# Head sums of a linear attention: products moving 256 tokens wide against shifted head columns, summed rows turned back by transposes

## The chip, the cores and the metric

One NeuronCore of one Trainium2 chip runs the whole program. The metric is device microseconds of one execution; the profile is of one such execution.

## The reference

Input x is (8, 128, 16, 16) float32: eight images of 256 positions with 128 channels. A convolution-like attention, a linear attention over images and a mixture of experts follow each other:

```python
x = conv_attention(x)                      # per image: softmax(q.T k + mask) over 256 positions, x + gamma * out
t = to_tokens(x)                           # (8, 256, 128)
t = t + linear_attention(layernorm(t))     # L = 8 (images), N = 256 positions, 8 heads of 16
t = t + moe(layernorm(t))                  # 8 experts, top 2, F = 256
```

The part that matters is the linear attention. Its sequence axis is the image index, since the token array is read as (L, N, E) = (8, 256, 128):

```python
q = relu(query @ q_w.T + q_b); k = relu(query @ k_w.T + k_b); v = query @ v_w.T + v_b
q_ = concat([q * sin, q * cos]); k_ = concat([k * sin, k * cos])   # theta = pi/2 * (l + 1) / L
qkv = einsum(q_, cumsum(k_ v));  denom = max(einsum(q_, cumsum(k_)), 1e-6)
attn = (qkv / denom) @ out_w.T + out_b
```

For image i and each earlier or equal image j this needs, per position and head, the score cos(pi/2 (i - j)/8) times the sum over 16 channels of q_i k_j. The denominator is the sum of the scores over j, the output their weighted sum of v_j.

## The kernel before

The work is a software pipeline over eight images. Each engine has its own list of stages; `run_step(step, (stage, lag), ...)` calls each stage for image `step - lag`, in the order written. Engines keep in step by semaphores alone. VectorE's lags are 3 larger than TensorE's for the same piece of work. The order inside a step is therefore fixed on each engine:

- TensorE: lin_proj_qk, lin_proj_v, route_rank, conv_proj_v, lin_out_turn, conv_turn, conv_scores, route_logits, lin_out, lin_turn, conv_out, lin_scores (first share), conv_proj_qk, lin_scores (second share), route_turn.
- ScalarE: route_xT, conv_qk, lin_qk, conv_v, lin_v, lin_aT, conv_pT, lin_xT, route_exp, conv_exp.
- VectorE: among others lin_eps, lin_sum (den), route_eps, lin_floor, route_weights, lin_inverse, lin_norm (xn), lin_weights (sco), route_base (base), lin_products (qk), route_where, lin_values (num), lin_products, conv_max, lin_values, route_slots (slot), route_top, route_norm (xrow), route_index.
- POOL: scatter (four indirect DMAs per image), rstd_lin and rstd_ffn (both written rs).

The linear attention keeps channels on partitions. `qk[:, j, :]` holds the products of this image's q with image j's k, 128 channels by 256 positions; for images from 3 on VectorE makes them in two shares. lin_scores (L655) then sums over the 16 channels of each head by a matmul: the products of 128 positions are the stationary operand and 8 head columns of the constants (ones of a head's channels, times the cosine of the gap i - j) are the moving one. Output is positions by heads, in PSUM bank 6, for each j and each half of the positions: two calls a slab j, 72 in all. A float32 call shows as two records. VectorE reads it twice: lin_sum (L858, den) sums over j, and after a floor and a reciprocal lin_weights (L874, sco) scales it. lin_values (L889, num) multiplies with v, and lin_out_turn (L667) sums over j by accumulating transposes. Bank 6 is written by TensorE again only when sco is done.

The routing of the experts runs in the same steps. rank (L700, L701) feeds base (L982), where, and slot (L997), which releases the scatters (L448) of the rows to memory. After the steps comes a table and then the expert stage: 39 blocks of gathered rows through two matmul stages.

Of the kernel before, what the change touches and what calls it, by code (L numbers as in the profile page):

```python
# [8 lines left out]
ACT = mybir.ActivationFunctionType  # L9
# [6 lines left out]
P = 128  # L16
B = 8
N = 256
T = N // P
# [3 lines left out]
H = 8  # L23
# [21 lines left out]
BANK_SC = 6  # L45
# [6 lines left out]
C_ID = 0  # L52
C_COS = C_ID + P
# [35 lines left out]
def hybrid_block(nc, x_ch, x_tok, w_conv, w_lin, w_router, w13, w2, vecs, bias_rows, cst_f, cst_tri, cst_dest,  # L89
                 out):  # L90
    ctx = ExitStack()
    with ctx:
        def sb(name, shape, dt=F32):
            return ctx.enter_context(nc.sbuf_tensor(name, shape, dt))

        def sem(name):
            return ctx.enter_context(nc.semaphore(name))
# [14 lines left out]
        CF = sb("CF", [P, C_END])  # L112
# [37 lines left out]
        qk = sb("qk", [P, 2, B, N])  # L150
# [2 lines left out]
        dinv = sb("dinv", [P, 2, T * H])  # L153
        sco = sb("sco", [P, 2, B, T * H])
        num = sb("num", [P, 2, B, T * P])
        attT = sb("attT", [P, 2, N])
        t2 = sb("t2", [P, NT, P])

# [47 lines left out]
        bank = lambda n: ps[:, n, :]  # L206
# [8 lines left out]
        ps_qk = bank(BANK_QK).rearrange("p (a n) -> p a n", a=2)  # L215
        ps_v = bank(BANK_V)[:, 0:T * P].rearrange("p (t c) -> p t c", t=T)
        ps_sc = bank(BANK_SC)[:, 0:B * T * H].rearrange("p (j g) -> p j g", j=B)
        ps_aT = bank(BANK_AT)[:, 0:N]
        ps_y = bank(BANK_Y)[:, 0:T * P].rearrange("p (t c) -> p t c", t=T)

# [19 lines left out]
        ld_cst = sem("ld_cst")  # L240
# [26 lines left out]
        lv_done = sem("lv_done")  # L267
        lv_read = sem("lv_read")
        qk_done = sem("qk_done")
        sc_done = sem("sc_done")  # L270
        sco_done = sem("sco_done")
        num_done = sem("num_done")
# [61 lines left out]
        def halves(i):  # L334

            return ((0, i + 1),) if i < SPLIT_FROM else ((0, (i + 1) // 2), ((i + 1) // 2, i + 1))

        def pieces(n):

            return sum(len(halves(i)) for i in range(n))  # L340

        def run_step(step, *stages):

            for stage, lag, *which in stages:
                if 0 <= step - lag < B:
                    stage(step - lag, *which)
# [71 lines left out]
        @block.gpsimd  # L418
        def _(pool):

            pool.memset(pad[:, 0:DEST_COL], 0.0).then_inc(pad_ready, 1)
            pool.memset(pad[:, DEST_COL:ROW].bitcast(I32), SKIP).then_inc(pad_ready, 1)
            pool.wait_ge(ld_dest, 16)
            pool.tensor_copy(xrow[:, :, :, DEST_COL].bitcast(I32).rearrange("p t c -> p (t c)"),
                             DEST[:, :]).then_inc(dest_ready, 1)

            def rstd_lin(i):

                pool.wait_ge(ve1_done, i + 1)
                if i >= 2:  # L430
                    pool.wait_ge(xn_done, 2 * (i - 1))
                pool.tensor_tensor(rs1[:, i % 2, :], ve1[:, i % 2, :], CF[:, C_HALF:C_HALF + T], ALU.pow).then_inc(rs1_done, 1)  # L432

            def rstd_ffn(i):
                pool.wait_ge(ve2_done, i + 1)
                if i >= 2:
                    pool.wait_ge(xrow_done, 2 * (i - 1))
                pool.tensor_tensor(rs2[:, i % 2, :], ve2[:, i % 2, :], CF[:, C_HALF:C_HALF + T], ALU.pow).then_inc(rs2_done, 1)

            def scatter(i, t):  # L440

                pool.wait_ge(slot_done, i + 1)
                pool.wait_ge(w_done, 2 * (i + 1))
                pool.wait_ge(xrow_done, 2 * (i + 1))
                pool.wait_ge(dest_ready, 1)
                for c in range(TOP_K):
                    g = (i * T + t) * TOP_K + c
                    pool.indirect_dma_start(rows_x, bass.IndirectOffsetOnAxis(ap=slot[:, g:g + 1], axis=0),  # L448
                                            xrow[:, i * T + t, c, :], None, bounds_check=DUMMY + P - 1,
                                            oob_is_err=False).then_inc(scattered, 16)  # L450

            for step in range(STEPS):
                run_step(step, (scatter, 9, 0), (scatter, 9, 1), (rstd_lin, 2), (rstd_ffn, 6))


            last_row = pool.to_reg(TOP_K * TOKENS - 1)
            for s in range(BLOCKS):
                n = s % RING
                pool.wait_ge(yb_done, s + 1)
                pool.indirect_dma_start(  # L460
                    rows_y, bass.IndirectOffsetOnAxis(ap=xb[:, n, DEST_COL:ROW].bitcast(I32), axis=0),
                    yb[:, n, :], None, bounds_check=last_row, oob_is_err=False).then_inc(yb_stored[n], 16)

        @block.scalar
        def _(act):
# [51 lines left out]
            def lin_v(i):  # L517
                act.wait_ge(lv_done, i + 1)
                act.activation(vt[:, i, :].rearrange("p (t c) -> p t c", t=T), ps_v, ACT.Copy).then_inc(lv_read, 1)  # L519

            def lin_aT(i):
                act.wait_ge(aT_done, i + 1)
                if i >= 2:
                    act.wait_ge(y_done, i - 1)
                act.activation(attT[:, i % 2, :], ps_aT, ACT.Copy).then_inc(aT_read, 1)
# [11 lines left out]
                act.activation(eg[:, i % 2, :], gap[:, i % 2, :], ACT.Exp).then_inc(eg_done, 1)  # L537

            for step in range(STEPS):
                run_step(step, (route_xT, 8), (conv_qk, 1), (lin_qk, 4), (conv_v, 1), (lin_v, 5), (lin_aT, 6), (conv_pT, 2),  # L540
                         (lin_xT, 3), (route_exp, 8), (conv_exp, 1))


# [23 lines left out]
        def _(pe):  # L567
# [76 lines left out]
            def lin_scores(i, share):  # L644

                if share >= len(halves(i)):
                    return
                first, end = halves(i)[share]
                pe.wait_ge(qk_done, pieces(i) + share + 1)
                if i >= 1:  # L650
                    pe.wait_ge(sco_done, i)
                for j in range(first, end):
                    heads = CF[:, C_COS + (i - j) * H:C_COS + (i - j + 1) * H]
                    for t in range(T):
                        last = pe.matmul(ps_sc[:, j, t * H:(t + 1) * H], qk[:, i % 2, j, t * P:(t + 1) * P], heads,  # L655
                                         start=True, stop=True)
                if end == i + 1:
                    last.then_inc(sc_done, 1)

            def lin_out_turn(i):  # L660

# [40 lines left out]
                last.then_inc(rank_done, 1)  # L702

            for step in range(STEPS):
                run_step(step, (lin_proj_qk, 4), (lin_proj_v, 5), (route_rank, 9), (conv_proj_v, 1), (lin_out_turn, 6),
                         (conv_turn, 2), (conv_scores, 1), (route_logits, 8), (lin_out, 6), (lin_turn, 3), (conv_out, 2),
                         (lin_scores, 4, 0), (conv_proj_qk, 0), (lin_scores, 4, 1), (route_turn, 7))

# [52 lines left out]
        def _(dv):  # L761
# [19 lines left out]
            for n in range(3):  # L781
                last = dv.tensor_copy(BIAS[32 * n:32 * n + 1, :], b_part[n][32 * n:32 * n + 1, :])
# [60 lines left out]
            def lin_products(i, share):  # L843

                if share >= len(halves(i)):
                    return
                first, end = halves(i)[share]
                dv.wait_ge(lqk_read, 2 * (i + 1))
                if i >= 2:
                    dv.wait_ge(sc_done, i - 1)  # L850
                dv.tensor_tensor(qk[:, i % 2, first:end, :], kT[:, first:end, :],  # L851
                                 qT[:, i % 2, :].unsqueeze(1).broadcast_to([P, end - first, N]), ALU.mult)\
                  .then_inc(qk_done, 1)
# [146 lines left out]
            for step in range(STEPS):  # L1000
                run_step(step, (route_mask, 12), (lin_add, 10), (route_hits, 12), (conv_add, 6), (lin_stats, 6),
                         (conv_inverse, 5), (route_stats, 10), (route_sum, 12), (route_seen, 12, 0), (lin_moments, 6),
                         (conv_scale, 5), (route_moments, 10), (route_seen, 12, 1), (lin_eps, 6), (route_first, 12),
                         (lin_sum, 8), (route_eps, 10), (lin_floor, 8), (route_weights, 12),
                         (lin_inverse, 8), (lin_norm, 6), (lin_weights, 8), (route_base, 12), (lin_products, 7, 0),
                         (route_where, 12), (lin_values, 8, 0), (lin_products, 7, 1), (conv_max, 4), (lin_values, 8, 1),
                         (route_slots, 12), (route_top, 11), (route_norm, 10), (route_index, 11))
# [112 lines left out]
```

## Time and profile before

| | us |
|---|---|
| median of 3 runs | 216.99 |
| lowest and highest | 213.37, 217.86 |
| the profiled execution, its time | 216.28 |
| its span, first to last instruction | 214.4 |

| engine | busy us | share of the span |
|---|---|---|
| TensorE matmul | 159.2 | 74% |
| TensorE weight load | 144.6 | 67% |
| VectorE | 130.1 | 61% |
| ScalarE | 68.5 | 32% |
| POOL | 81.4 | 38% |

The mean granted TensorE clock was 0.855 of full speed. The image pipeline takes the time to about 114 us, the table and the last scatters to about 128 us, the expert stage the rest. A record's busy time includes its latency and records overlap, so the cost of one in a stream is the distance between starts, or the time of a merged group by its count. Idle time of an engine that nobody waits for costs nothing.

### The profile page before, as it was taken

The page shows a single profiled execution, that of the slowest core. Times are in us where ns is not written, and L with a number is a line of the kernel's source. Part 1 is how long each engine was busy: PE and PEld are TensorE (multiplying, and loading weights), DVE is VectorE, ACT ScalarE, POOL GpSimd, SP SyncE. Part 2 cuts the span into 40 slices and gives each one's busy share as a digit, 9 for nine tenths or more (in the row PEclk, how much of TensorE's full clock was granted, in tenths as well). Part 3 has the DMA queues.
Part 4 walks back from the last instruction along what each step waited for, and adds up shares of the span by engine and source line. Part 5 has one row for each costly group of instructions (what it writes and reads, how often), then busy time and mean ns, then how long its engine had stood idle before and what let it go on. Part 6 is the DMA issues. An engine that isn't in the chain of part 4 may idle for free.

```text
span 214.4 us, 4203 instructions
## 1 busy us (share of the span) xinstructions
PE 159.2 (74%) x1157; PEld 144.6 (67%) x1157; DVE 130.1 (61%) x519; ACT 68.5 (32%) x202; POOL 81.4 (38%) x94
## 2 busy tenths in 40 slices
PE   0979999999997999939240079998979898985000
PEld 0757899999996999829220059998879888884000
DVE  0646777898995939493763124657465756663154
ACT  2267766554613130110140004333233333340000
POOL 0002110220236260827877500655555555657100
PEclk9999999999997559675755559999999999999655
DMA  5899200000001010101112323222322222110386
GB/s 128 229 276 396 101 2 0 3 0 3 2 12 37 3 50 2 54 12 38 50 51 88 113 62 91 62 74 61 94 63 73 68 79 66 51 46 10 84 260 244
DMA packets 15476, 16.81 MB, mean 78 GB/s; under 512 B 3083, under 2 KB 14032, under 8 KB 15198
## 3 DMA queue, kind: packets, MB, share of 16 engines
q1 hardware_dynamic: 12606, 12.05, 18.9%
q0 software_dynamic: 2272, 4.24, 6.0%
q10 hardware_dynamic: 576, 0.27, 0.5%
q8 instruction: 10, 0.16, 0.3%
q14 instruction: 12, 0.10, 0.2%
HBM read 10.66 MB, written 6.33 MB: 79 GB/s over the span
## 4 chain that ended last, share of the span: by engine, by line
PE 43%; DVE 23%; issue 18%; DMA 5%; POOL 3%; ACT 2%; SPq 2%; another core or an unknown queue 1%; DVEq 1%; POOLq 0%
PE ps L737 12%; PE ps L728 8%; PE ps L655 4%; PE ps L596 3%; DVE yb L1053 3%; DMA y<-rows_y 3%; DVE num L889 2%; PE ps L616 2%; PE ps L747 2%; DVE xrow L921 2%; PE ps L581 2%; DVE qk L851 1%; PE ps L582 1%; POOL rows_y L460 1%
## 5 line engine op out<-in xcount | busy, mean ns | idle before, releaser
L460 POOL DMA_INDIRECT rows_y<-yb,xb x39 | 37.9, 972 | 40.0 <-DVE yb L1053 35.4
L448 POOL DMA_INDIRECT rows_x<-xrow,slot x32 | 31.6, 987 | 27.7 <-DVE slot L997 19.4
L728 PE MATMUL ps<-xbT,WB 128*128 128x128 f32 x312 | 41.2, 275 | 0.2 <-DVE WB L1043 0.2
L728 PEld LDWEIGHTS ps<-xbT,WB 128*128 128x128 f32 x312 | 37.9, 192 | 0.5 <-DVE hid L1036 0.5
L1036 DVE TENSOR_TENSOR hid<-gate,ps 128x256 f32<-128x256 f32 x39 | 16.4, 421 | 25.6 <-issue 12.6
L737 PE MATMUL ps<-W,hid 128*128 x156 | 25.8, 288 | 6.9 <-DVE yb L1053 5.7
L737 PEld LDWEIGHTS ps<-W,hid 128*128 128x128 f32 x156 | 20.4, 191 | 10.4 <-issue 10.4
L552 ACT ACTIVATE xbT<-ps 128x128 f32<-128x128 f32 x39 | 10.8, 277 | 37.1 <-PE ps L719 33.3
L432 POOL TENSOR_TENSOR rs<-ve,CF 128x2 f32<-128x2 f32 x8 | 5.6, 702 | 42.7 <-DVE ve L833 42.7
L558 ACT ACTIVATE gate<-ps 128x256 f32<-128x256 f32 x39 | 15.0, 385 | 20.8 <-PE ps L728 20.0
L655 PEld LDWEIGHTS ps<-CF,qk 128*128 128x128 f32 x144 | 19.7, 219 | 0.1
L655 PE MATMUL ps<-CF,qk 128*128 128x8 f32 x144 | 19.5, 271 | 0.0
L1053 DVE TENSOR_SCALAR yb<-ps,xb 128x128 f32<-128x128 f32 x39 | 13.6, 349 | 5.8 <-PE ps L737 5.5
L1043 DVE COPY WB<-W 128x512 f32 x39 | 16.2, 418 | 1.1 <-issue 1.1
L667 PE MATMUL ps<-CF,num 128*128 128x128 f32 x72 | 13.4, 353 | 0.0
L851 DVE TENSOR_TENSOR qk<-kT,qT 128x768 f32<-128x768 f32 (+3 forms) x13 | 11.6, 892 | 1.4 <-ACT kT L515 1.4
L889 DVE TENSOR_TENSOR num<-vt,sco 128x768 f32<-128x768 f32 (+3 forms) x13 | 11.5, 893 | 0.8 <-ACT vt L519 0.8
L667 PEld LDWEIGHTS ps<-CF,num 128*128 128x128 f32 x72 | 11.6, 188 | 0.0
L719 PE MATMUL ps<-CF,xb 128*128 128x128 f32 x39 | 10.8, 278 | 0.4 <-ACT xbT L552 0.4
L581 PE MATMUL ps<-X,WC 128*65 128x256 f32 x16 | 5.4, 420 | 5.2 <-DMA XT<-in_x_tok 5.2
L596 PE MATMUL ps<-ck,cq 65*128 65x256 f32 x32 | 8.7, 396 | 0.1
L537 ACT ACTIVATE eg<-gap 128x2 f32<-128x2 f32 x8 | 1.6, 204 | 21.7 <-DVE gap L937 20.2
(122 smaller groups left out, 284.7 us busy)
## 6 DMA issues: line engine op xcount, KB each, us to landing
xb<-rows_x SPq DMA_DIRECT2D x39, 65.0 KB
W<-in_w SPq DMA_DIRECT2D x1, 2048.0 KB, 10.1
y<-rows_y SPq DMA_DIRECT2D x8, 192.0 KB, 4.8
X<-in_x_ch SPq DMA_DIRECT2D x8, 128.0 KB, 2.9
XT<-in_x_tok SPq DMA_DIRECT2D x8, 128.0 KB, 3.4
W<-in_w SPq DMA_DIRECT2D x1, 1024.0 KB, 12.1
out_tok<-y SPq DMA_DIRECT2D x4, 192.0 KB, 3.3
rows_y<-yb,xb POOLq DMA_INDIRECT x39
```

What stands on the lines that cost most here:

```text
L448: pool.indirect_dma_start(rows_x, bass.IndirectOffsetOnAxis(ap=slot[:, g:g + 1], axis=0), xrow[:, i * T + t, c, :], None, bounds_check=DUM ...
L460: pool.indirect_dma_start(rows_y, bass.IndirectOffsetOnAxis(ap=xb[:, n, DEST_COL:ROW].bitcast(I32), axis=0), yb[:, n, :], None, bounds_che ...
L558: act.activation(gate[:, s % 2, :], ps_gu[s % 2][:, 0:F], ACT.Silu).then_inc(gate_done, 1)
L596: last = pe.matmul(ps_sim[:, t, :], cq[:, b, t * P:(t + 1) * P], ck[:, b, :], start=True, stop=True)
L655: last = pe.matmul(ps_sc[:, j, t * H:(t + 1) * H], qk[:, i % 2, j, t * P:(t + 1) * P], heads, start=True, stop=True)
L667: last = pe.matmul(ps_aT[:, t * P:(t + 1) * P], num[:, i % 2, j, t * P:(t + 1) * P], ident, start=(j == 0 and t == 0), stop=(j == i), is_t ...
L728: last = pe.matmul(ps_gu[s % 2][:, k * P:(k + 1) * P], WB[:, s % 2, k * P:(k + 1) * P], xbT[:, s % 3, :], start=True, stop=True)
L737: last = pe.matmul(ps_yb, hid[:, s % 3, k * P:(k + 1) * P], W2[:, bass.ds(e * (FK * P) + k * P, P)], start=(k == 0), stop=(k == FK - 1))
L889: dv.tensor_tensor(num[:, b, first:end, :].rearrange("p j (g d) -> p (j g) d", d=D), vt[:, first:end, :].rearrange("p j (g d) -> p (j g) d ...
L1036: dv.tensor_tensor(hid[:, s % 3, :], gate[:, s % 2, :], ps_gu[s % 2][:, F:2 * F], ALU.mult)\
L1043: dv.tensor_copy(WB[:, s % 2, :], W13[:, bass.ds(experts[s] * (2 * F), 2 * F)]).then_inc(wb_done, 1)
L1053: dv.tensor_scalar(yb[:, n, :], ps_yb, xb[:, n, W_COL:W_COL + 1], None, ALU.mult).then_inc(yb_done, 1)
```

## The change

The head sums are made with the operands the other way round. The products of slab j move, 256 positions in one call, and the stationary operand is a window of a zero-padded block HZ: head columns of the gap i - j at column block j, zeros elsewhere. All slabs of an image accumulate into one PSUM region of (i + 1) * 8 rows by 256 positions, beside the old region in bank 6. ScalarE copies these rows to SBUF (lin_wide), and TensorE turns them back by two transposes (lin_turn_scores) into the place and layout in which VectorE read them before. POOL makes HZ at the start. lin_turn_scores stands behind lin_proj_v of the next step, lin_wide behind conv_qk of the next step. sc_done, for which den waits, now comes from the transposes.

```diff
+        HZ = sb("HZ", [P, B, (2 * B - 1) * H])
+        sums = sb("sums", [B * H, 2, N])
...
+        ps_wide = bank(BANK_SC)[0:B * H, B * T * H:B * T * H + N]
...
+            pool.memset(HZ[:, :, :], 0.0).then_inc(heads_ready, 1)
+            pool.wait_ge(heads_ready, 1)
+            pool.wait_ge(ld_cst, 16)
+            pool.tensor_copy(HZ[:, :, (B - 1) * H:B * H],
+                             CF[:, C_COS:C_COS + B * H].rearrange("p (g h) -> p g h", g=B)).then_inc(heads_ready, 1)
...
+            def lin_wide(i):
+
+                act.wait_ge(wide_done, i + 1)
+                if i >= 2:
+                    act.wait_ge(sc_done, i - 1)
+                act.activation(sums[0:(i + 1) * H, i % 2, :], ps_wide[0:(i + 1) * H, :], ACT.Copy).then_inc(wide_read, 1)
...
-                run_step(step, (route_xT, 8), (conv_qk, 1), (lin_qk, 4), (conv_v, 1), (lin_v, 5), (lin_aT, 6), (conv_pT, 2),
+                run_step(step, (route_xT, 8), (conv_qk, 1), (lin_wide, 5), (lin_qk, 4), (conv_v, 1), (lin_v, 5), (lin_aT, 6), (conv_pT, 2),
...
-                if i >= 1:
+                if i == 0:
+                    pe.wait_ge(heads_ready, 2)
+                else:
                     pe.wait_ge(sco_done, i)
                 for j in range(first, end):
-                    heads = CF[:, C_COS + (i - j) * H:C_COS + (i - j + 1) * H]
-                    for t in range(T):
-                        last = pe.matmul(ps_sc[:, j, t * H:(t + 1) * H], qk[:, i % 2, j, t * P:(t + 1) * P], heads,
-                                         start=True, stop=True)
+                    at = (B - 1 - j) * H
+                    last = pe.matmul(ps_wide[0:(i + 1) * H, :], HZ[:, i - j, at:at + (i + 1) * H], qk[:, i % 2, j, :],
+                                     start=(j == 0), stop=(j == i))
                 if end == i + 1:
-                    last.then_inc(sc_done, 1)
+                    last.then_inc(wide_done, 1)
+
+            def lin_turn_scores(i):
+
+                pe.wait_ge(wide_read, i + 1)
+                for t in range(T):
+                    last = pe.transpose(ps_sc[:, 0:i + 1, t * H:(t + 1) * H],
+                                        sums[0:(i + 1) * H, i % 2, t * P:(t + 1) * P],
+                                        CF[0:(i + 1) * H, C_ID:C_ID + (i + 1) * H])
+                last.then_inc(sc_done, 1)
...
-                run_step(step, (lin_proj_qk, 4), (lin_proj_v, 5), (route_rank, 9), (conv_proj_v, 1), (lin_out_turn, 6),
+                run_step(step, (lin_proj_qk, 4), (lin_proj_v, 5), (lin_turn_scores, 5), (route_rank, 9), (conv_proj_v, 1), (lin_out_turn, 6),
...
                 if i >= 2:
-                    dv.wait_ge(sc_done, i - 1)
+                    dv.wait_ge(wide_done, i - 1)
                 dv.tensor_tensor(qk[:, i % 2, first:end, :], kT[:, first:end, :],
```

## Rows read from the trace of the kernel before

**Rows 1.** Busy time by stage: window, length, each engine's busy us (records), clock, DMA.

```profile
20.00:28.00 8.00, 8.00 (x56) 7.30 (x55) 6.05 (x28) 6.36 (x18) 1.39 (x2) 1.00 0.35 140
...
52.00:60.00 8.00, 8.00 (x75) 7.85 (x74) 7.86 (x44) 4.36 (x13) 1.37 (x2) 1.00 0.01 3
```

**Rows 2.** The page's group of L655, then pieces of the chain: start, us, what.

```profile
L655 PE MATMUL ps<-CF,qk 128*128 128x8 f32 x144 | 19.5, 271 | 0.0
...
38.63 0.43 PE ps L633 x2
...
70.69 5.78 PE ps L655 x28
...
76.99 0.85 PE ps L633 x2
```

**Rows 3.** Timeline, weight loads of transposes and narrow head sums at full clock.

```profile
59.13 0.21 PEld L624 LDWEIGHTS ps<-CF,xn 128*128 128x128 f32 x2
...
60.20 2.76 PEld L655 LDWEIGHTS ps<-CF,qk 128*128 128x128 f32 x24
```

**Rows 4.** Timeline of the step of image 3, [idle before <-releaser].

```profile
46.61 0.23 DVE L858 TENSOR_REDUCE den<-ps 128x16 f32<-128x64 f32 x1
...
47.52 0.47 ACT L479 ACTIVATE ck<-ps,VEC 65x256 f32<-65x256 f32 x1
...
48.10 0.22 PE L641 MATMUL ps<-BIAS,ONES 65*128 65x128 bf16 x1
...
48.74 0.69 DVE L851 TENSOR_TENSOR qk<-kT,qT 128x512 f32<-128x512 f32 x1 [0.72 <-ACT kT L515]
...
49.61 0.69 DVE L889 TENSOR_TENSOR num<-vt,sco 128x512 f32<-128x512 f32 x1 [0.17 <-ACT vt L519]
```

**Rows 5.** Timeline from den of image 4 to the xn behind the scatters.

```profile
56.24 0.23 DVE L858 TENSOR_REDUCE den<-ps 128x16 f32<-128x80 f32 x1
...
61.13 0.18 DVE L997 TENSOR_REDUCE slot<-where 128x4 int32<-128x32 f32 x1
...
68.06 0.60 DVE L840 TENSOR_SCALAR xn<-t,mv,rs 128x128 f32<-128x128 f32 x2 [2.31 <-POOL rs L432]
```

**Rows 6.** Timeline of the step of image 6, VectorE.

```profile
76.50 0.28 DVE L858 TENSOR_REDUCE den<-ps 128x16 f32<-128x112 f32 x1 [1.03 <-PE ps L655]
...
77.57 0.28 DVE L874 TENSOR_TENSOR sco<-ps,dinv 128x112 f32<-128x112 f32 x1
...
79.99 0.17 DVE L982 TENSOR_TENSOR base<-ps,CF 128x16 f32<-128x16 f32 x1 [2.15 <-PE ps L701]
```

**Rows 7.** TensorE by stretches of 1 us: busy us (records), granted clock, DMA, GB/s.

```profile
71.00:72.00 1.00, 1.00 (x6) 0.50 0.00 0
...
79.00:80.00 1.00, 1.00 (x10) 0.50 0.20 67
...
83.00:84.00 1.00, 1.00 (x12) 1.00 0.00 0
...
88.00:89.00 1.00, 1.00 (x7) 0.50 0.20 62
```

**Rows 8.** Timeline of the step of image 7, VectorE.

```profile
88.11 0.29 DVE L874 TENSOR_TENSOR sco<-ps,dinv 128x128 f32<-128x128 f32 x1
...
91.16 0.17 DVE L982 TENSOR_TENSOR base<-ps,CF 128x16 f32<-128x16 f32 x1 [2.76 <-remote]
```

**Rows 9.** Timeline of POOL, first and last of 20 scatters behind 94 us.

```profile
94.75 1.03 POOL L448 DMA_INDIRECT rows_x<-xrow,slot  x1 [3.69 <-DVE slot L997]
...
120.42 0.97 POOL L448 DMA_INDIRECT rows_x<-xrow,slot  x1 [0.30 <-issue]
```

**Rows 10.** Timeline of POOL at the start.

```profile
0.73 0.21 POOL L421 MEMSET pad<- 128x129 f32 x1 [0.29 <-POOLq L1112]
...
7.89 0.24 POOL L424 COPY xrow<-DEST 128x32 int32<-128x32 int32 x1 [6.92 <-DMA DEST<-in_cst_dest]
...
16.55 0.72 POOL L432 TENSOR_TENSOR rs<-ve,CF 128x2 f32<-128x2 f32 x1 [8.41 <-DVE ve L833]
```

More of the change, by code:

```diff
@@ L269, in hybrid_block @@
         qk_done = sem("qk_done")
+        heads_ready = sem("heads_ready")
+        wide_done = sem("wide_done")
+        wide_read = sem("wide_read")
         sc_done = sem("sc_done")
```

## The prediction

> **What bounds the kernel now.** I read the profile in this order. First the table of stages: from 20 to 60 us TensorE is busy without a gap at the full clock, while VectorE climbs from 6.1 of 8 us to 7.9 of 8; from 71 us on the clock of TensorE is low part of the time [rows 1, 7]. So two engines are near their limits together, and what one step of the pipeline (one image) costs depends on which of them waits for the other. Then the chain of waits and the timeline, to see who hands over to whom. The head sums (L655) are 144 records, 72 calls with 8 moving columns, 19.5 us of busy time [rows 2]. Their result goes straight to VectorE's den (L858). VectorE's program is one in-order list per step: den, floor, inverse, xn, sco, base, qk products, num products, slot. Whatever holds den holds all of these. From 61 us on a third engine enters: slot releases four scatters on POOL, then rs, then xn [rows 5]. From 94.75 us POOL scatters almost without pause to 121.4 us [rows 9], and the expert stage waits for that. So a shift of the slot that starts the row at 94.75 us arrives undiminished at the end, and that shift is what has to be worked out. Nothing in the expert stage changes.
>
> **Head sums on TensorE.** Removed per head slab (one j): two calls, four records. Added: one call, two records, moving 256 columns. At the full clock, 24 old records took 2.76 us, 0.115 each, so 0.46 us a slab [rows 3]. The new form does not exist before; its nearest row is L633, also 256 float32 columns moving, two records in 0.43 us [rows 2]. It is long enough to hide its weight load, and I take 0.43. At the low clock: old 28 records in 5.78 us, 0.206 each, 0.83 a slab; L633 takes 0.85 [rows 2]. So the main edit is worth about -0.03 us a slab at full clock, +0.02 at low clock: over 36 slabs nearly nothing. A bound on the other side is that the narrower stationary (8 to 64 columns) makes it no faster, since the moving columns already set the 0.43.
>
> **Added on TensorE.** Two transposes a step. The nearest row is L624, two transposes, 0.21 us of weight loads [rows 3]; 0.2 us at full clock, 0.4 at low. Over steps 0 to 3 TensorE so gains about +0.3 us on balance by the fourth turn (three turns 0.6, ten slabs -0.3).
>
> **Added on ScalarE, and the wait.** A copy of at most 64x256 out of PSUM, like the other 256-wide copies, 0.4 us. It stands behind route_xT and conv_qk in ScalarE's list and before lin_qk. TensorE's transposes wait for it, and behind them in TensorE's list stand route_rank, conv_proj_v and the rest of the step; behind the copy stand qT, kT, cv and vt, whose readers are VectorE's products. In step i=3, ck is written until 47.99 us, lin_proj_v is issued until about 48.1 [rows 4]. With TensorE 0.3 later, the copy runs about 48.3 to 48.7 and the transposes 48.75 to 48.95: TensorE stalls about 0.35 us there. VectorE's den of this step, at 46.61 before, can start at about 49.1: **2.5 us later**, because the scores used to be complete before lin_proj_qk and lin_proj_v ran and are now turned behind both. Of that, VectorE absorbs what it idled: 0.72 before qk and 0.17 before num [rows 4]. The next den (56.24) would come 1.6 us late; TensorE's turn of that step is ready at about 57.75, so it adds nothing. There is no idle time left up to slot at 61.13, so slot, the four scatters, rs and xn at 68.06 are **1.6 us late** [rows 5]. The den of image 5 is turned in the shadow of the 2.31 us that VectorE waits for rs in this step [rows 5]; without that cover it would cost about 1 us. In the steps before i=3 the same wait exists, but TensorE is the limit there and the products still arrive before it wants them: I cost it at nothing beyond TensorE's own +0.3.
>
> **Image 6, where the chain goes through TensorE.** Here den waits for L655 (1.03 us), and base then waits for the rank matmul until 79.99 [rows 6]: TensorE sets the time. All of it ran at clock 0.50, that is 1.2 GHz [rows 7]. If the clock stays low: 1.6 carried in; seven slabs +0.2; then route_turn, lin_proj_qk, lin_proj_v as before (3.4 of the 3.49 us from 76.50 to 79.99); the turn 0.4; and now den, floor, inverse and sco come after them rather than beside them, 1.35 us (76.50 to 77.85) [rows 6]. Base starts at 76.50 + 1.6 + 0.2 + 3.4 + 0.4 + 1.35 = 83.4, **+3.4 us**. If the clock is full instead: seven slabs take 3.0 instead of 5.95, the matmuls behind them 1.7 instead of 3.4, the turn 0.2 instead of 0.4, so 3.4 - 2.95 - 1.7 - 0.2 = **-1.4 us**. Which? Over 71 to 80 us TensorE is busy throughout, yet the clock came back only after the narrow stream had given way to wide matmuls; at 83 it was full, and at 88, after 32 more narrow records, it was low again [rows 7]. The new stream is wide, so I expect the clock back part way through it, and take the middle of both ends, **+1.0 us**.
> The Trainium skill, TensorE: Matmul & The Clock Gate, "Part 1: The HAM clock gate", says that the throttle is the default state and that activity releases it. Read so that any gapless stream will do, the shape of the matmuls would change nothing, and the low-clock result above would stand; this trace has TensorE busy 1.00 beside clock 0.50 [rows 7].
>
> **Image 7 and the tail.** Sco is done at 88.40 and base starts only at 91.16, released by nothing that the profile names [rows 8]. Its price is 2.76 us, it lies in the low-clock stretch after the narrow stream, and no other base shows it. If it stays, the shift of +1.0 goes through to POOL at 94.75. If it goes, the shift is 1.0 - 2.76 = -1.8. The turn of image 7 lands within 0.2 us of where VectorE wants it. As the cause isn't shown I keep the wait in the sum.
>
> **Set-up.** POOL gets a memset of 960 columns and a 64-column copy. The pad memset of 129 columns took 0.21 us; in proportion 1.6 us. POOL idled 6.92 us before the copy at 7.89 and 8.41 before the first rs at 16.55 [rows 10]: cost nothing, 1.8 us if that cover were gone. Head sums want HZ only after 23 us.
>
> **Sum.** 1.6 us at slot of image 1, moved to +1.0 by the step of image 6, carried through: span 214.4 + 1.0 = 215.4, and 1.9 us around the span gives 217.3. The profiled run (216.28) lies 0.7 below the median of the runs, from which the same step gives 218.0; I say 217.6.
>
> **Rivals.**
> Forecast, +1.0 (its own range -1 to +2.5, 215.5 to 219.5): chance 0.40.
> Low clock through image 6: +3.4, 220. For it: the stretch starts after TensorE idled around 68 us, and the new version idles there longer, since VectorE is late and TensorE not. Against: the wide stream. Chance 0.20, still within 2%.
> Slower, one mechanism: the clock stays low on through the scores of image 7 too. These took 32 records, 3.7 us at full clock; eight slabs at 0.85 are 6.8, +3.1, and with the +3.4 that leads to it +6.5, 223. It decides the verdict once about 0.9 of those 3.1 us arrive at den of image 7. For it: more waiting on VectorE between the streams. Against: in before the clock did return by 83 us. Chance 0.17.
> Faster: no fall of the clock near 88 us, and the unexplained 2.76 us goes with it: -1.8, 214.9; with the full clock for image 6 too, -1.4 - 2.8 = -4.2, 212.7. For it: the only such wait sits in that stretch. Against: a half clock alone cannot make a 2.76 us wait. Chance 0.23, of which 0.10 beyond 2%.
> The change might also not do what it says, were a wide slab dearer than L633; I see nothing for that.
>
> **How the numbers follow.** A difference of about 2% (4.3 us) is what a measurement of this kernel can tell from no change. Faster by that: 0.11. Slower: the third case and the upper part of the second, 0.19. Within: 0.70. The range 213.5 to 221.5 leaves out the last part of the fast case and most of the slow one.
>
> **What would show it.** L655 should read 72 records with 256 columns, two in 0.43 us; transposes about 0.1 us each; den of image 3 some 2.5 us later against its scores, slot of image 1 1.6 us late; granted clock between 72 and 80 us above 0.50; base of image 7 with or without its 2.76 us. The prediction falls if TensorE shows long idle times in 25 to 60 us (then the turn stalls the pipeline every step), or if VectorE's delay isn't carried over by POOL's scatters.

## The result, and the profile after

The changed kernel takes 217.12 us (median of 10 runs, 215.09 to 219.43). Ten runs of the kernel before, beside it, have a median of 214.29, not the 216.99 of the first three. The ratio is 1.0129, 95% interval 1.0088 to 1.0169: **slower by 1.3%, about 2.8 us**, within the 2% that was called no change. Medians here are of all runs and ratios of each kernel's fast runs alone (within 1.5% of its fastest), so the two need not agree. The two profiled executions happen to be equal, 216.28 and 216.29 us with a span of 214.4 each: the one of the kernel before lies 2.0 us above its median, that of the changed kernel 0.8 below. So their totals say nothing, and where the 2.8 us of the medians arise at the end of the program can't be read from this pair. What their stages show is a delay inside the pipeline.

Busy time by stage of the changed kernel, columns as in [rows 1]:

```profile
20.00:28.00 8.00, 8.00 (x53) 6.63 (x53) 4.95 (x26) 6.02 (x18) 1.38 (x2) 1.00 0.39 161
...
52.00:60.00 8.00, 8.00 (x56) 6.23 (x54) 7.39 (x36) 4.12 (x14) 0.66 (x2) 1.00 0.00 1
...
68.00:76.00 8.00, 5.58 (x38) 4.12 (x37) 5.97 (x25) 1.88 (x5) 3.65 (x5) 0.83 0.07 25
```

TensorE is as full as in [rows 1] and issues fewer records; VectorE does less per stage, since the pipeline advances more slowly. The page's groups of the wide head sums and of den:

```profile
L674 PE MATMUL ps<-qk,HZ 128*64 128x256 f32 (+7 forms) x72 | 18.4, 399 | 0.0
...
L674 PEld LDWEIGHTS ps<-qk,HZ 128*64 128x64 f32 (+7 forms) x72 | 8.3, 127 | 7.4 <-issue 1.7
...
L886 DVE TENSOR_REDUCE den<-ps 128x16 f32<-128x16 f32 (+7 forms) x8 | 1.9, 233 | 11.7 <-PE ps L683 11.7
```

Half the records of [rows 2] take 18.4 us instead of 19.5. Den waits 11.7 us in its eight steps for the transposes (L683). The step of image 3, to be read beside [rows 4]: weight loads of TensorE, then the copy and den.

```profile
45.72 0.57 PEld L674 LDWEIGHTS ps<-qk,HZ 128*32 128x32 f32 x4
46.70 0.19 PEld L599 LDWEIGHTS ps<-X,WC 128*65 128x65 f32 x2 [0.41 <-issue]
...
47.71 0.57 PEld L674 LDWEIGHTS ps<-qk,HZ 128*32 128x32 f32 x4 [0.38 <-issue]
48.69 0.20 PEld L712 LDWEIGHTS ps<-CF,xrow 128*128 128x128 f32 x2 [0.41 <-issue]
...
50.16 0.36 ACT L537 ACTIVATE sums<-ps 32x256 f32<-32x256 f32 x1
...
50.56 0.20 PEld L683 LDWEIGHTS ps<-CF,sums 32*128 32x128 f32 x2 [0.19 <-ACT sums L537]
...
50.91 0.22 DVE L886 TENSOR_REDUCE den<-ps 128x16 f32<-128x64 f32 x1 [2.35 <-PE ps L683]
```

Behind each of the two streams of wide sums here, and before the second, the weight load of the next matmul starts late, 0.4 us after the last load, and at the same time as its own matmul. The same places in the kernel before have no such idle time:

```profile
43.80 0.97 PEld L655 LDWEIGHTS ps<-CF,qk 128*128 128x128 f32 x8
44.70 0.20 PEld L581 LDWEIGHTS ps<-X,WC 128*65 128x65 f32 x2
...
45.40 1.08 PEld L655 LDWEIGHTS ps<-CF,qk 128*128 128x128 f32 x8
46.32 0.28 PEld L684 LDWEIGHTS ps<-CF,xrow 128*128 128x128 f32 x2
```

VectorE's later marks, to be read beside [rows 5], [rows 6] and [rows 8]:

```profile
64.71 0.18 DVE L1025 TENSOR_REDUCE slot<-where 128x4 int32<-128x32 f32 x1
...
71.64 0.60 DVE L868 TENSOR_SCALAR xn<-t,mv,rs 128x128 f32<-128x128 f32 x2 [1.77 <-POOL rs L443]
...
81.49 0.27 DVE L886 TENSOR_REDUCE den<-ps 128x16 f32<-128x112 f32 x1 [2.44 <-PE ps L683]
...
82.92 0.17 DVE L1010 TENSOR_TENSOR base<-ps,CF 128x16 f32<-128x16 f32 x1 [0.21 <-remote]
...
91.59 0.16 DVE L1010 TENSOR_TENSOR base<-ps,CF 128x16 f32<-128x16 f32 x1
```

The first slot is 3.6 us late (61.13 before), base in the step of image 6 is 2.9 us late (79.99), and the next base only 0.4 us (91.16), because the 2.76 us wait is absent. Most of the delay is thus given back between 64 and 92 us. TensorE by stretches, as in [rows 7], and the chain's piece of the stream of image 6:

```profile
74.00:75.00 1.00, 1.00 (x6) 0.50 0.00 0
...
76.00:77.00 1.00, 1.00 (x4) 0.63 0.00 0
...
78.00:79.00 1.00, 1.00 (x6) 1.00 0.18 62
```

```profile
74.81 4.13 PE ps L674 x14
```

It took 5.78 us before, all at the low clock [rows 2].

Behind the pipeline the delay can't be followed to the end in this pair. The last slot starts at 113.87 us (113.77 before), the last scatter of the pipeline at 121.53 (120.42), and the first matmul of the expert stage at 126.34 (127.68). The chain of the kernel before does not run over POOL's scatters there but over the last base and VectorE's table:

```profile
112.81 0.70 DVE base L982
...
120.68 1.38 DVE first_f L1021
...
124.32 3.57 PE ps L747 x16
```

### The profile page after: what moved, and what is told of

The parts are those of the page before. It is cut to its first block, busy times and chain, and to the rows that moved or that the text cites. A ratio compares the mean times of both kernels' runs of the same rounds, so it can differ in the third digit from the quotient of the medians.

```text
span 214.4 us, 4109 instructions
## 1 busy us (share of the span) xinstructions
PE 158.3 (74%) x1101; PEld 131.7 (61%) x1101; DVE 128.3 (60%) x519; ACT 69.9 (33%) x210; POOL 83.6 (39%) x96
## 4 chain that ended last, share of the span: by engine, by line
PE 56%; DVE 15%; issue 13%; DMA 6%; SPq 3%; POOL 3%; ACT 2%; DVEq 1%; POOLq 0%; another core or an unknown queue 0%
PE ps L765 11%; PE ps L756 10%; PE ps L674 5%; PE ps L614 3%; PE ps L634 3%; DMA y<-rows_y 3%; DVE yb L1081 2%; PE ps L695 2%; PE ps L599 2%; POOL rows_x L459 2%; PE ps L658 2%; PE ps L775 2%; DVE num L917 2%; PE ps L600 2%; PE ps L624 2%
## 5 line engine op out<-in xcount | busy, mean ns | idle before, releaser
L459 POOL DMA_INDIRECT rows_x<-xrow,slot x32 | 32.3, 1011 | 24.4 <-DVE slot L1025 15.1
L674 PE MATMUL ps<-qk,HZ 128*64 128x256 f32 (+7 forms) x72 | 18.4, 399 | 0.0
L674 PEld LDWEIGHTS ps<-qk,HZ 128*64 128x64 f32 (+7 forms) x72 | 8.3, 127 | 7.4 <-issue 1.7
L695 PE MATMUL ps<-CF,num 128*128 128x128 f32 x72 | 10.9, 305 | 0.0
L695 PEld LDWEIGHTS ps<-CF,num 128*128 128x128 f32 x72 | 9.4, 159 | 0.0
L599 PE MATMUL ps<-X,WC 128*65 128x256 f32 x16 | 5.5, 426 | 5.3 <-DMA XT<-in_x_tok 5.3
L886 DVE TENSOR_REDUCE den<-ps 128x16 f32<-128x16 f32 (+7 forms) x8 | 1.9, 233 | 11.7 <-PE ps L683 11.7
L704 PE MATMUL ps<-WL,attT 128*128 128x128 f32 x32 | 6.7, 318 | 2.7 <-ACT attT L543 2.7
```

The source lines that it names most:

```text
L674: last = pe.matmul(ps_wide[0:(i + 1) * H, :], HZ[:, i - j, at:at + (i + 1) * H], qk[:, i % 2, j, :], start=(j == 0), stop=(j == i))
L695: last = pe.matmul(ps_aT[:, t * P:(t + 1) * P], num[:, i % 2, j, t * P:(t + 1) * P], ident, start=(j == 0 and t == 0), stop=(j == i), is_t ...
```

## The experiments

What follows was measured in three groups, each kernel beside the kernel before on the same chip. The whole time scatters by several us between runs (the kernel before: 213.4 to 222.0), and the ratios of one kernel differ between groups. So I also read a distance inside the profile that hardly scatters: **from the first weight load of the head sums of image 0 to that of image 4**. It is 29.08 us before (23.61 to 52.69) and 31.95, 31.96, 31.95 and 31.96 us in four profiles of the changed kernel. It measures the pipeline up to image 4 and not the whole time. The weight loads of the kernel before:

```profile
23.61 0.53 PEld L655 LDWEIGHTS ps<-CF,qk 128*128 128x128 f32 x4
...
52.69 2.31 PEld L655 LDWEIGHTS ps<-CF,qk 128*128 128x128 f32 x20
```

and of the changed kernel:

```profile
23.63 0.10 PEld L674 LDWEIGHTS ps<-qk,HZ 128*8 128x8 f32 x2
...
55.58 1.88 PEld L674 LDWEIGHTS ps<-qk,HZ 128*40 128x40 f32 x10
```

**Group 1: is it den's wait or TensorE's time?** Theory A: the later release of den holds VectorE and so the pipeline (the step of the prediction). Theory B: TensorE's own time per step grew by more than predicted, and den's wait only mirrors it.

The changed kernel again, no edit.

> The changed kernel unaltered, timed beside the other three against the kernel before. Both theories expect it 2.5 to 3 us slower than before (ratio 1.009 to 1.017), with den waiting about 2 us for the turned scores in most steps and TensorE taking about 0.6 us more per step between 24 and 48 us than before.

Measured: 220.08 us beside 218.10, ratio 1.0244 (1.0137 to 1.035), above the range expected.

Only the wait, in the kernel before:

```diff
                 dv.wait_ge(sc_done, i + 1)
+                dv.wait_ge(lv_done, i + 1)
                 dv.tensor_reduce(den[:, i % 2, :], ...
```

> The kernel before with its narrow head sums, and one wait added: VectorE's den of an image also waits until lin_proj_v of that image is done, which is where the new kernel turns its scores. No work is added on any engine. Theory A (the later release of den, and all that stands behind it on VectorE, is what the change costs) expects most of the loss here, 2 to 3 us slower than before. Theory B (TensorE's own added time per step is the cost, and VectorE's wait only mirrors a VectorE that is ahead) expects 0 to 1 us.

Measured: 219.87 us, ratio 1.0102 (0.990 to 1.031), which decides nothing. The distance does:

```profile
24.70 0.53 PEld L655 LDWEIGHTS ps<-CF,qk 128*128 128x128 f32 x4
...
53.77 2.31 PEld L655 LDWEIGHTS ps<-CF,qk 128*128 128x128 f32 x20
```

29.07 us, as before, although den waited 1.2 to 1.7 us in each of these steps. Up to image 4 the late den costs nothing. From the first stream to that of image 5 it is 37.19 us (36.59 before): 0.6 us there, and not growing afterwards (59.8 against 59.2 us to image 7). Theory A holds for 0.6 us only. One limit remains: den waits 1.6 to 2.35 us in these steps of the changed kernel, up to 1 us longer than here.

Only the transposes, in the kernel before:

```diff
                     last = pe.matmul(ps_v[:, t, :], ONES[:, :], vb_row, start=False, stop=True)
+                for t in range(T):
+                    last = pe.transpose(bank(BANK_V)[:, T * P + t * 64:T * P + (t + 1) * 64], CF[0:64, C_ID:C_ID + P],
+                                        CF[0:64, C_ID:C_ID + 64])
                 last.then_inc(lv_done, 1)
```

> The kernel before with two transposes of a constant, 64 rows by 128 columns each, added per step right behind the matmuls of lin_proj_v, in free columns of the same bank: TensorE's added work without the new order, the copy or the wide sums. Their result is not used. Two transposes are about 0.22 us per step at full clock. Theory A expects at most 0.5 us slower than before. Theory B expects 0.22 us in each of some five steps in which TensorE sets the pace, about 1 to 1.5 us.

Measured: 220.45 us, ratio 1.0117 (0.9975 to 1.0258). The distance is 30.70 us (23.33 to 54.03), +1.62 us over four steps: 0.41 us a step, twice what the two transposes cost by their records. That is above what Theory B expected for these steps, 0.22 each. The weight load of the added pair again starts late:

```profile
32.77 0.20 PEld L643 LDWEIGHTS ps<-CF 64*128 64x128 f32 x2 [0.16 <-issue]
```

The turn earlier, in the changed kernel (of each list only the part that changes is shown):

```diff
-(route_xT, 8), (conv_qk, 1), (lin_wide, 5), (lin_qk, 4)
+(lin_wide, 5), (route_xT, 8), (conv_qk, 1), (lin_qk, 4)
...
-(lin_proj_qk, 4), (lin_proj_v, 5), (lin_turn_scores, 5), (route_rank, 9)
+(lin_proj_qk, 4), (lin_turn_scores, 5), (lin_proj_v, 5), (route_rank, 9)
```

> The changed kernel with the scores turned one stage earlier: the two transposes stand ahead of lin_proj_v instead of behind it, and ScalarE's copy is first in its step. All work is kept, den is released about 0.7 us earlier. Theory A expects about a third to a half of the loss back, 1 to 1.5 us faster than the changed kernel. Theory B expects no gain (within 0.5 us), or a loss if TensorE then waits for the copy.

Measured: 219.60 us, ratio 1.0177 (1.0089 to 1.0266), 0.5 us below its partner and well within the scatter. Den's wait in the step of image 3 shrinks only from 2.35 to 2.08 us, and the distance is 32.16 us (24.86 to 57.02), 0.2 longer than without the edit. Counted from the start of its own stream, den is released 0.6 us earlier in all four steps. So an earlier release gains nothing while TensorE sets the pace. Theory B stands for the distance; what it lacks is why TensorE lost 2.9 us where the records explain 0.5.

**Group 2: where TensorE's time goes.** Theory C: next weights aren't loaded under a running matmul where one of the two uses a part of the array's rows or columns, so each change leaves a gap. Theory D: the gaps belong to long matmuls or to the waits behind them.

> The changed kernel unaltered again, as the partner of the three kernels beside it. Expected 2 to 4 us slower than before. From the first head-sum stream to that of image 4 it should again need 31.9 us, against 29.1 before.

Measured: 218.56 us beside 218.15, ratio 1.002 (0.9987 to 1.0054); distance 31.95 us. The distance is as expected, the time is not: 0.4 us slower instead of 2 to 4.

One size changed, the stationary window always 128 columns (and HZ, sums and ps_wide sized to it):

```diff
-                    last = pe.matmul(ps_wide[0:(i + 1) * H, :], HZ[:, i - j, at:at + (i + 1) * H], qk[:, i % 2, j, :],
+                    last = pe.matmul(ps_wide, HZ[:, i - j, at:at + P], qk[:, i % 2, j, :],
                                      start=(j == 0), stop=(j == i))
```

> The changed kernel with one size changed: the stationary window of the wide head sums is 128 columns instead of 8 to 64, the rows above (i + 1) * 8 being sums against zero columns; copy and transposes as before. Theory C (TensorE cannot load the next weights while a matmul on a part of the array runs, so each change between a part and the whole of the array leaves a gap of 0.1 to 0.4 us) expects the gaps behind the wide streams gone and 0.2 to 0.3 us less per step, 1 us or more by image 4, with the gaps round the transposes left. Theory D (the gaps come from the length of the wide matmuls or from a wait behind them) expects no change in the gaps, and the same 31.9 us from the first stream to that of image 4.

Measured: 217.98 us, ratio 0.997 (0.993 to 1.001). The same place as above, at image 3:

```profile
44.71 0.73 PEld L674 LDWEIGHTS ps<-qk,HZ 128*128 128x128 f32 x4
45.47 0.35 PEld L599 LDWEIGHTS ps<-X,WC 128*65 128x65 f32 x2
...
46.33 0.84 PEld L674 LDWEIGHTS ps<-qk,HZ 128*128 128x128 f32 x4
47.20 0.36 PEld L712 LDWEIGHTS ps<-CF,xrow 128*128 128x128 f32 x2
...
49.23 0.20 PEld L683 LDWEIGHTS ps<-CF,sums 32*128 32x128 f32 x2 [0.19 <-ACT sums L537]
```

The idle time round the streams is gone, and the distance is 30.69 us (23.36 to 54.05), 1.26 us shorter, with the same moving columns and the same waits. That is against theory D. **More weights to load, and less time.** The 1.26 us are the price of five streams (images 0 to 2 one each, image 3 two, for its two shares), so an end of a stream costs about 0.13 us, an estimate and less than the idle time of the weight loads beside it. Theory C as worded goes too far, though: operands of 65 columns (L599) and of 65 rows (L659) are a part of the array too, and no late load stands behind or before them but at the wide streams and the transposes. What is shown holds for stationary operands of 8 to 64 columns and transposes of 8 to 64 rows. The Trainium skill, TensorE: Matmul & The Clock Gate, "Part 2: What happens when you issue a matmul", has TensorE pull a weight load ahead of running matmuls when row groups don't conflict or when it goes to the background buffer; the loads here are pulled ahead in whole-array streams and not after those of 8 to 64 columns.

In addition the transposes whole, 128x128, with the turned scores 128 columns apart (not shown: ScalarE copies all 128 rows, and den and sco read the scores with the new spacing):

```diff
+        ps_turned = bank(BANK_SC)[:, 0:N]
+        ps_sc = ps_turned.rearrange("p (t g h) -> p g t h", t=T, h=H)
...
-                    last = pe.transpose(ps_sc[:, 0:i + 1, t * H:(t + 1) * H],
-                                        sums[0:(i + 1) * H, i % 2, t * P:(t + 1) * P],
-                                        CF[0:(i + 1) * H, C_ID:C_ID + (i + 1) * H])
+                    last = pe.transpose(ps_turned[:, t * P:(t + 1) * P], sums[:, i % 2, t * P:(t + 1) * P], ident)
```

> As the kernel with the 128-column window, and in addition all 128 rows copied and turned back by two 128x128 transposes, the turned scores lying 128 columns apart in the bank. Now no head-sum matmul uses a part of the array. Theory C expects the gaps round the transposes gone too, another 0.2 us per step, so that of the 2.8 us lost up to image 4 only about 1 us is left, and a time 1 to 2 us below the changed kernel. Theory D expects no difference from the changed kernel.

Measured: 217.72 us, ratio **0.9925 (0.9885 to 0.9964)**. The distance is 30.07 us (24.24 to 54.31), another 0.62 us shorter.

```profile
24.24 0.30 PEld L675 LDWEIGHTS ps<-qk,HZ 128*128 128x128 f32 x2
...
54.31 2.03 PEld L675 LDWEIGHTS ps<-qk,HZ 128*128 128x128 f32 x10
```

The same with the turn ahead of lin_proj_v and the copy first, as in group 1:

> As the kernel with whole-array sums and transposes, with the transposes ahead of lin_proj_v and ScalarE's copy first in its step. With the gaps away TensorE is less of a limit, so the earlier release of den should count now from image 5 on: 0 to 1 us below its partner with the late turn. If TensorE still sets the pace everywhere: no difference, or 0.2 us per step more where TensorE waits for the copy.

Measured: 216.78 us, ratio 1.0001 (0.9951 to 1.0051): no difference from the kernel before by its ratio. The distance to image 4 is the same 30.07 us; to image 5 it is 37.78 instead of 38.18 us.

**Group 3: repeats, and the price of a turn.**

> The changed kernel unaltered, as partner once more. The three comparisons with the kernel before gave ratios of 1.013, 1.024 and 1.002; expected here 1.00 to 1.02, and 31.9 us from the first head-sum stream to that of image 4.

Measured: 217.23 us beside 216.66, ratio 1.0071 (1.001 to 1.0131).

> The version with whole-array sums and transposes, late turn, repeated: it gave 0.9925 of the kernel before. If that was the gaps saved together with the clock that comes back during the stream of image 6, it should again lie 1 to 2 us below the changed kernel and 0 to 2 us below the kernel before. If it was chance, it lies between them.

Measured: 216.16 us, ratio 0.9986 (0.9905 to 1.0066); distance 30.07 us.

> The same with the turn ahead of lin_proj_v, repeated. If the release of den matters once TensorE has slack, it is 0.3 to 1 us faster than its late partner; if TensorE sets the pace, they are equal within 0.5 us.

Measured: 214.49 us, ratio **0.9948 (0.9899 to 0.9996)**; 30.07 us to image 4, 37.78 to image 5.

```profile
23.45 0.30 PEld L675 LDWEIGHTS ps<-qk,HZ 128*128 128x128 f32 x2
...
53.52 2.03 PEld L675 LDWEIGHTS ps<-qk,HZ 128*128 128x128 f32 x10
```

Both whole-array versions have lower medians and ratios than the changed kernel in both groups. The intervals lie apart in two of these four comparisons, 0.9925 against 1.002 and 0.9948 against 1.0071, and overlap in the others. Against the kernel before, two of their four intervals exclude no change and two don't. The early turn has the lowest medians, 1.4 and 2.2 us below the kernel before, but its first ratio is 1.0001. So the whole-array versions are no slower than before, within 0.7%; whether they are faster stays open.

Each pair of transposes issued twice:

```diff
-                for t in range(T):
+                for t in list(range(T)) * 2:
                     last = pe.transpose(ps_turned[:, t * P:(t + 1) * P], sums[:, i % 2, t * P:(t + 1) * P], ident)
```

> The whole-array version with the two transposes of each step issued twice (the second pair rewrites the same values). The price of two whole-array transposes by itself: if a transpose costs its 0.11 us and no gap, each step of TensorE is 0.22 us longer, so the first stream to that of image 4 takes 0.9 us more than its partner's 30.1 us. If each turn costs a fixed stall of its own, more than 0.3 us a step.

Measured: 217.53 us, ratio 1.0104 (1.0052 to 1.0156). Distance 30.94 us (23.47 to 54.41), +0.87: 0.22 us a step, the bare records and no stall.

That gives an account of the 2.87 us lost up to image 4:

| part | us | from |
|---|---|---|
| part-array windows in the streams | 1.26 | 31.95 - 30.69 |
| part-array transposes | 0.62 | 30.69 - 30.07 |
| the transposes themselves | 0.87 | 30.94 - 30.07 |
| the rest, head sums included | 0.12 | 30.07 - 29.08 - 0.87 |
| den's wait | 0.00 | 29.07 - 29.08 |

The rest is itself a balance. In the step of image 3 TensorE waits 0.21 us for ScalarE's copy, in the whole-array version too, and ten slabs at 0.43 instead of 0.46 us save something on the other side.

```profile
49.56 0.20 PEld L684 LDWEIGHTS ps<-CF,sums 128*128 128x128 f32 x2 [0.21 <-ACT sums L538]
```

This is an account of the pipeline up to image 4. It is not one of the whole time: that the loss there is about as large as the 2.8 us between the medians is a coincidence of two numbers, since the medians of the two kernels differ by 2.8, 2.0, 0.4 and 0.6 us in the four comparisons while the distance stays at 31.95 us.

**The clock.** No kernel was made for it, but the profiles divide by width. From the start of the stream of image 6 to that of image 7 the kernels with narrow sums need 12.50 (before), 12.41 (late den) and 12.92 us (more turns), the changed kernel 9.74 and its early turn 10.49 us, the three kernels of group 2 with 128-column windows 10.52, 9.90 and 10.09 us. With the late den, TensorE is busy without a gap and stays low:

```profile
74.00:75.00 1.00, 1.00 (x7) 0.50 0.00 0
76.00:77.00 1.00, 1.00 (x6) 0.50 0.08 29
78.00:79.00 1.00, 1.00 (x5) 0.50 0.20 67
```

In the wide kernels the clock came back to 1.00 before the stream ended, and in one (the 128-column window with part transposes) it had not fallen (there it fell in the stream of image 7, whose weight loads took 5.0 us instead of the 3.3 us of the early whole-array version). This is a division of profiles by width, not an experiment on it. Against the 12.50 us of the kernel before, 2 to 2.8 us are given back here, and so a loss of 3.8 us by image 5 (40.35 against 36.59 us from the first stream) is 1.6 us by image 7 (60.84 against 59.20).

## Why the prediction was right, and where it was not

**The time.** 217.6 was forecast, 217.12 measured, in the range and within 2%. But the difference forecast was +1.0 us and the measured one is +2.8 us. Two errors met, and that the time came out within 0.5 us is luck: the three runs shown before had a median 2.7 us above that of the ten, and the loss was put 1.8 us too low. The sign was right: all four ratios of the changed kernel are above 1, though one (1.002) is not clear of it. The size is not settled, as their medians differ by 0.4 to 2.8 us; what is settled is that the delay inside the pipeline was not made as forecast.

**Head sums on TensorE: sized well, its surroundings not.** 0.43 us a slab is what the records show (in the chain six records take 1.41 us and ten 2.28 at full clock, 0.87 us for two slabs), and the account above has only 0.12 us left for this edit and all the rest. The sentence that a narrower stationary "makes it no faster" stopped one step short: it makes the neighbours later, 1.26 us over four steps. This is a term that was missing.

**Added on TensorE: the step that failed.** "+0.3 us on balance by the fourth turn" was in fact 1.9 us by the stream of image 3 (22.09 against 20.19 us from the first). The two transposes were costed from L624, whole 128x128 transposes, 0.21 us. The new ones have 8 to 64 rows and cost about 0.4 us with the gaps round them. The row was near in kind but not in the use of the array.

**ScalarE's copy and den's wait: the wait was right, its price was wrong.** Den of image 3 was forecast 2.5 us late, 0.3 of it TensorE's. It is 4.3 us late (50.91 against 46.61): the load behind its stream is 2.4 us late (48.69 against 46.32), and 1.9 us are the turn behind the two projections, near the 2.2 forecast. VectorE idled 2.35 us for it, and TensorE waited 0.19 us for the copy instead of 0.35. But the 1.6 us put on the pipeline for it are 0 up to image 4 and 0.6 us at image 5, by the experiment that adds nothing but the wait. The prediction said that in the steps before i=3 "TensorE is the limit there"; this was true one image longer. The first slot came 3.6 us late instead of 1.6: 2.9 us are TensorE's by image 4.

**Image 6: right.** The middle between two ends was taken, not a time worked out for it, with the clock back part way through the stream. Measured: clock 0.50, 0.63, then 1.00 between 74 and 79 us. The step was to move the delay from 1.6 to 1.0, by -0.6; it moved from 3.6 to 2.9, by -0.7.

**Image 7: open.** The 2.76 us wait was kept in the sum and was absent from the new profile. Beside it the kernel with the late den, whose sums are narrow, has no such wait either in its profile, and the one with more transposes has one of 1.45 us at that base. With wide sums, a wait that the profile names in the same way (remote) stands before another base, that of image 6's step: 1.41 us with the early turn and 1.06 us with the 128-column window. So such waits are not tied to narrow sums. The cause stays open, and with it 2.76 us of this comparison. No run was made for it.

**The tail: the path was read wrong.** The shift was to arrive undiminished at the end because POOL scatters until 121.4 us and "the expert stage waits for that". The last scatter ended at 121.39 us, and the chain of the kernel before was then still in VectorE's table, until the matmuls at 124.32. In the profiled pair the shift was 0.4 us at the base of image 7, 0.1 at the last slot, 1.1 at the last scatter and -1.3 at the first matmul of the expert stage. What the chain runs over there also differs between profiles: in the changed kernel's it is a transfer of the padding rows (119.48 to 122.28 us). So how much of a delay in the pipeline reaches the end is not shown.

**Set-up: right.** The first stream starts at 23.63 us against 23.61.

**The rivals.** The low clock through image 6, and through image 7, did not come about in the changed kernel. The faster case had its full clock near 88 us and its missing wait, yet the base of image 7 was 0.4 us late instead of 1.8 early, since the delay carried in was 3.6 us instead of 1.6. The prediction named long TensorE idle times as what would make it fall; the cost came with late weight loads, idle for 0.2 to 0.4 us, which the busy share of the matmuls doesn't show at all: 8.00 of 8.00.

## What to carry to other kernels

A stationary operand of at most 64 columns, or a transpose of at most 64 rows, was not cheaper here: round it the next weights are loaded late. So try padding with zeros to the whole array (1.88 of the 2.87 us here up to image 4) and look for the idle time in the weight loads, not in the matmuls' busy share. Where two engines are both nearly full, find which of them paces each stage by adding nothing but the wait in question; a visible wait of 1.2 to 1.7 us in each of four steps cost nothing. Follow a delay to the end along the chain before calling it undiminished. And take the starting point from enough runs: three were 2.7 us off.

## What the runs showed of the hardware that was not expected

Widening the stationary window from between 8 and 64 columns to 128 shortened the distance to image 4 by 1.26 us at the same moving work. TensorE busy 1.00 kept a granted clock of 0.50 (1.2 GHz) through the narrow streams of image 6 in all three profiles of kernels with them, and came back to 1.00 (2.4 GHz) during the wide ones, but for one kernel in which it had not fallen. The Trainium skill, TensorE: Matmul & The Clock Gate, "Part 1: The HAM clock gate", says that activity releases the throttle; the narrow streams of image 6 kept TensorE busy 1.00 and did not release it. And distances within the pipeline repeat within 0.01 us between executions while the whole time scatters by several us, so part of a change can be read in one profile that the total hides.
